# Half of the high one-hots of a node histogram as signs on ScalarE, with PSUM banks of their own, and weight loads moved to SyncE

## The diff under test

In each group of eight columns, the high parts of the first four are no longer compared on VectorE. ScalarE writes the sign of (number - high part - 0.5) for 197 numbers, a step from -1 to +1; TensorE counts these steps in two PSUM banks of their own (PS[4], PS[5]), and at the end half the difference of neighbouring entries gives the counts, which are added to those of the other banks. The other four columns stay as they were. Of the weight loads, ScalarE issues the first 16 without waiting for cleared blocks, and then makes its signs; SyncE issues all the others, and those that go into cleared blocks last.

```diff
--- before.py
+++ after.py
@@ -596,13 +596,14 @@
             for k in range(4):
                 r0 = 8 * k + 4 * g2
                 loads.append((W0S[g2 * D:(g2 + 1) * D, k, :, :], w0[r0:r0 + 4].rearrange("x i o -> i x o")))
+        into_blocks = []
         for h in range(2):
             q = slice(h * D, (h + 1) * D)
-            loads += [(bd["w1"][q, q], w1), (bd["wr"][q, q], wr_k.rearrange("f h d -> f (h d)")),
+            into_blocks += [(bd["w1"][q, q], w1), (bd["wr"][q, q], wr_k.rearrange("f h d -> f (h d)")),
                       (bd["we"][q, q], we_k.rearrange("f h d -> f (h d)")),
                       (bd["z"][q, q], wih[:, 64:128]), (bd["r"][q, q], wih[:, 0:64]), (bd["in"][q, q], wih[:, 128:192]),
-                      (bd["hz"][q, q], whh[:, 64:128]), (bd["hr"][q, q], whh[:, 0:64]), (bd["hn"][q, q], whh[:, 128:192]),
-                      (t_ws2[:, q], ws_k), (t_p3[:, q], wpre[128:192, :])]
+                      (bd["hz"][q, q], whh[:, 64:128]), (bd["hr"][q, q], whh[:, 0:64]), (bd["hn"][q, q], whh[:, 128:192])]
+            loads += [(t_ws2[:, q], ws_k), (t_p3[:, q], wpre[128:192, :])]
             for n, v in enumerate((ws_b, wr_b.rearrange("h d -> (h d)"), we_b.rearrange("h d -> (h d)"), bpre, bpost,
                                    bih[64:128], bhh[64:128], bih[0:64], bhh[0:64], bih[128:192], bhh[128:192])):
                 loads.append((t_bias[q, n:n + 1], column(v)))
@@ -628,8 +629,10 @@
         HOT_LO = [TY[k][:].rearrange("p a (b l) -> p (a b) l", l=256) for k in range(2)]
 
         def hot_hi(k, c):
-            return words((SQ, Y)[c // 4][k]).bitcast(BF16)[:, (c % 4) * HIN:(c % 4 + 1) * HIN]
+            return words((SQ, Y)[c // 4][k]).bitcast(BF16)[:, (c % 4) * 256:(c % 4) * 256 + (HIN, HIN + 1)[c < 4]]
         hist = words(G[0])[:, 0:2 * HIN].rearrange("p (a h) -> p a h", h=HIN)
+        hi_n = words(XC[1])[:, 128:128 + NB]
+        below = [big[6][:, 512 + a * 256:512 + a * 256 + HIN] for a in range(2)]
         upto = words(G[1])[:, 0:P]
         group_one, group_sum = words(G[1])[:, P:P + HIN], big[7][:, 512:512 + HIN + 1]
         last_i, lane_i, pair_i, quarter_i, half_i, row_f = (
@@ -637,6 +640,7 @@
 
         BLOCKS = ("w1", "wr", "we", "z", "r", "in", "hz", "hr", "hn")
         EARLY = 16
+        SHARE = 16
 
         def early_rows(pool, groups):
             for i in groups:
@@ -662,24 +666,34 @@
 
             @block.sync
             def _(sp):
+                for t, v in loads[SHARE:]:
+                    sp.dma_start(t, v).then_inc(sem("weights loaded"), 16)
                 sp.wait_ge(sem("blocks cleared"), len(BLOCKS))
-                for t, v in loads[::2]:
+                for t, v in into_blocks:
                     sp.dma_start(t, v).then_inc(sem("weights loaded"), 16)
 
             @block.scalar
             def _(act):
-                act.wait_ge(sem("blocks cleared"), len(BLOCKS))
-                for t, v in loads[1::2]:
+                for t, v in loads[:SHARE]:
                     act.dma_start(t, v).then_inc(sem("weights loaded"), 16)
+                act.wait_ge(sem("groups"), 6)
+                for i in range(NPAIR):
+                    if i >= 2:
+                        act.wait_ge(sem("counted"), i - 1)
+                    for c in range(4):
+                        n = 8 * i + c
+                        nc.scalar.activation(hot_hi(i % 2, c), numbers[:, 0:HIN + 1], ACT.Sign, bias=hi_n[:, n:n + 1]).then_inc(sem("steps"), 1)
 
             @block.tensor
             def _(pe):
                 for i in range(NPAIR):
-                    pe.wait_ge(sem("hot"), 16 * i + 16)
+                    pe.wait_ge(sem("hot"), 12 * i + 12)
+                    pe.wait_ge(sem("steps"), 4 * i + 4)
                     for c in range(8):
                         for a in range(2):
-                            ins = nc.tensor.matmul(PS[6 + a][:, 0:HIN], HOT_LO[i % 2][:, c, a * P:(a + 1) * P], hot_hi(i % 2, c),
-                                                   start=(i + c == 0), stop=(i == NPAIR - 1 and c == 7))
+                            count = PS[4 + a][:, 0:HIN + 1] if c < 4 else PS[6 + a][:, 0:HIN]
+                            ins = nc.tensor.matmul(count, HOT_LO[i % 2][:, c, a * P:(a + 1) * P], hot_hi(i % 2, c),
+                                                   start=(i == 0 and c % 4 == 0), stop=(i == NPAIR - 1 and c % 4 == 3))
                     ins.then_inc(sem("counted"), 1)
                 pe.wait_ge(sem("order"), 1)
                 pe.wait_ge(sem("histogram"), 2)
@@ -688,7 +702,7 @@
                 nc.tensor.matmul(PS[2][:, 0:HIN], upto, hist[:, 0, :], start=True, stop=True)
                 nc.tensor.matmul(PS[2][:, HIN:2 * HIN], upto, hist[:, 1, :], start=True, stop=False)
                 nc.tensor.matmul(PS[2][:, HIN:2 * HIN], ones[:], hist[:, 0, :], start=False, stop=True).then_inc(sem("cumulated"), 1)
-                pe.wait_ge(sem("weights loaded"), 16 * len(loads))
+                pe.wait_ge(sem("weights loaded"), 16 * len(loads + into_blocks))
                 i64 = ident[0:D, 0:D]
                 nc.tensor.transpose(PS[0][0:D, 0:64], t_we[:], i64)
                 nc.tensor.transpose(PS[0][0:D, 64:128], t_w3[:], i64)
@@ -739,17 +753,26 @@
                 dve.wait_ge(g, 2)
                 nc.vector.tensor_copy(hi_f, hi_i).then_inc(g, 1)
                 nc.vector.tensor_copy(lo_f, lo_i).then_inc(g, 1)
-                dve.wait_ge(g, 5)
+                nc.vector.tensor_scalar(hi_n, hi_i, -1.0, -0.5, ALU.mult, ALU.add).then_inc(g, 1)
+                dve.wait_ge(g, 6)
                 for i in range(NPAIR):
                     if i >= 2:
                         dve.wait_ge(sem("counted"), i - 1)
                     for c in range(8):
                         n = 8 * i + c
                         nc.vector.tensor_scalar(HOT_LO[i % 2][:, c, :], numbers, lo_f[:, n:n + 1], None, ALU.is_equal).then_inc(sem("hot"), 1)
-                        nc.vector.tensor_scalar(hot_hi(i % 2, c), numbers[:, 0:HIN], hi_f[:, n:n + 1], None, ALU.is_equal).then_inc(sem("hot"), 1)
+                        if c >= 4:
+                            nc.vector.tensor_scalar(hot_hi(i % 2, c), numbers[:, 0:HIN], hi_f[:, n:n + 1], None, ALU.is_equal).then_inc(sem("hot"), 1)
                 dve.wait_ge(sem("counted"), NPAIR)
                 for a in range(2):
-                    nc.vector.tensor_copy(hist[:, a, :], PS[6 + a][:, 0:HIN]).then_inc(sem("histogram"), 1)
+                    nc.vector.tensor_scalar(below[a], PS[4 + a][:, 0:HIN], 0.5, None, ALU.mult).then_inc(sem("below"), 1)
+                dve.wait_ge(sem("below"), 2)
+                for a in range(2):
+                    nc.vector.scalar_tensor_tensor(out=below[a], in0=PS[4 + a][:, 1:HIN + 1], scalar=0.5, in1=below[a],
+                                                   op0=ALU.mult, op1=ALU.subtract).then_inc(sem("stepped"), 1)
+                for a in range(2):
+                    dve.wait_ge(sem("stepped"), a + 1)
+                    nc.vector.tensor_tensor(hist[:, a, :], PS[6 + a][:, 0:HIN], below[a], ALU.add).then_inc(sem("histogram"), 1)
                 w = sem("where steps")
                 nc.vector.memset(group_one, 1.0).then_inc(w, 1)
                 nc.vector.memset(group_sum[:, 0:1], 0.0).then_inc(w, 1)
```

## The program it belongs to

```python
edge_index = jnp.stack([src, dst])
h = jnp.maximum(_layernorm(x, axis=-1), 0.0)
x = x + _L0_gnn_ref(h, L0_gnn_weight, src, dst, edge_type_32, L0_gnn_E_per_rel)
h = jnp.maximum(_layernorm(x, axis=-1), 0.0)
x = x + _L1_gnn_ref(h, edge_index, L1_gnn_W, L1_gnn_gamma, L1_gnn_beta)
h = jnp.maximum(_layernorm(x, axis=-1), 0.0)
x = x + _L2_gnn_ref(h, src, dst, ...)
h = jnp.maximum(_layernorm(x, axis=-1), 0.0)
x = x + _L3_gnn_ref(h, edge_attr_4, node_vec, ..., edge_index)
```

## Baseline

| what | value |
|---|---|
| median of 3 runs | 2692.39 us (2692.17 to 2694.2) |
| profiled execution, its own time | 2693.97 us |
| span of the profile | 2692.3 us |
| busy, VectorE (DVE) | 1916.8 us (71%) |
| busy, TensorE (PE) | 1890.3 us (70%) |
| busy, GpSimd (POOL) | 1579.0 us (59%) |
| busy, ScalarE (ACT) | 985.1 us (37%) |

### Profiler output for the unedited kernel

One profiled execution on the slowest core, in us unless ns is written; L12 is line 12 of the kernel. 1 busy time (PEld: TensorE's weight loads), 2 busy tenths in 40 slices (PEclk: granted clock), 3 DMA queues, 4 the chain that ended last, 5 costly groups with the idle time before them and its releaser, 6 DMA issues. The chain is left out here.

```text
span 2692.3 us, 27094 instructions
## 1 busy us (share of the span) xinstructions
PE 1890.3 (70%) x5928; PEld 934.1 (35%) x5928; DVE 1916.8 (71%) x3542; ACT 985.1 (37%) x1677; POOL 1579.0 (59%) x1463
## 2 busy tenths in 40 slices
PE   2449999997666663434655224658888699999895
PEld 1324444443444431211222112224444244444342
DVE  6947787775888874654555575967887588887773
ACT  0000000000111123434454003747677476776563
POOL 3756666774655535657776122337775257777775
PEclk9969999998777776766777556969999799999997
DMA  2124444443222212321111243313332445555441
GB/s 71 30 71 117 134 121 126 137 114 95 47 47 48 48 25 103 117 79 25 25 25 22 77 137 112 117 49 95 86 94 74 117 129 152 144 148 139 125 133 43
DMA packets 154298, 242.29 MB, mean 90 GB/s; under 512 B 45017, under 2 KB 72900, under 8 KB 153381
## 3 DMA queue, kind: packets, MB, share of 16 engines
q1 hardware_dynamic: 111870, 203.58, 24.7%
q0 software_dynamic: 38400, 37.35, 8.0%
q10 hardware_dynamic: 3958, 0.63, 0.1%
HBM read 183.38 MB, written 66.71 MB: 93 GB/s over the span
## 5 line engine op out<-in xcount | busy, mean ns | idle before, releaser
L1148 POOL DMA_INDIRECT G<-ta,ST x400 | 391.6, 979 | 221.1 <-issue 114.6
L1033 PE MATMUL ps<-big,W0S 128*128 128x512 f32 x800 | 354.6, 597 | 7.5 <-DVE big L1073 7.5
L2241 POOL DMA_INDIRECT out_dram<-XG,SCT x200 | 246.3, 1232 | 103.8 <-issue 103.5
L890 ACT ACTIVATE SQ<-XC 128x512 f32<-128x512 f32 x100 | 63.0, 630 | 537.0 <-DVE XC L885 537.0
L970 POOL DMA_INDIRECT G<-in_x_dram,ST x200 | 198.4, 992 | 86.9 <-issue 64.7
L1033 PEld LDWEIGHTS ps<-big,W0S 128*128 128x128 f32 x800 | 149.6, 192 | 178.0 <-issue 170.0
L2234 POOL DMA_INDIRECT XD<-tb,ST x120 | 140.3, 1170 | 90.6 <-ACT ST L1142 54.6
L919 DVE TENSOR_TENSOR_SCAN S<-FL,CR,ps 64x512 f32<-64x512 bf16 x100 | 127.6, 1276 | 92.0 <-PE ps L1056 90.2
L1153 PE MATMUL ps<-ident,H 128*128 128x128 f32 x300 | 59.4, 331 | 187.9 <-DVE H L906 185.0
L72 ACT ACT_TABLE_LOAD x57 | 73.1, 1283 | 320.0 <-PEq L68 316.0
L978 POOL DMA_INDIRECT XG<-in_x_dram,ST x136 | 137.5, 1011 | 78.0 <-issue 46.2
(11 more groups left out here) (454 smaller groups left out, 4914.6 us busy)
## 6 DMA issues: line engine op xcount, KB each, us to landing
ta<-XD SPq DMA_DIRECT2D x50, 256.0 KB
Y<-XD SPq DMA_DIRECT2D x50, 256.0 KB, 2.4
W0S<-ew_d SPq DMA_DIRECT2D x25, 512.0 KB
TY<-rcnt_d SPq DMA_DIRECT2D x25, 512.0 KB
ta<-in_x_dram SPq DMA_DIRECT2D x25, 500.0 KB, 5.6
tb<-in_x_dram SPq DMA_DIRECT2D x25, 500.0 KB, 6.3
G<-in_x_dram SPq DMA_DIRECT2D x50, 224.0 KB
out_dram<-XG SPq DMA_DIRECT2D x50, 224.0 KB
```

Source lines behind the costliest of these rows:

```text
L1033: ins = nc.tensor.matmul(PS[2 + 2 * h + m][:], W0S[:, g, 2 * m:2 * m + 2, :].rearrange("p l o -> p (l o)"), MASKED[h][g], start=(g == 0), ...
L1148: nc.gpsimd.indirect_dma_start(G[k][:, c, :], None, table, bass.IndirectOffsetOnAxis(ap=ST[k][:, 0, c:c + 1], axis=0)).then_inc(sem(f"{nam ...
L2241: nc.gpsimd.indirect_dma_start(out, bass.IndirectOffsetOnAxis(ap=SCT[:, k, c:c + 1], axis=0), ROW[k][:, c, :], None, bounds_check=N - 1, o ...
```

## On the chip

About level: a run takes 0.32% less time than it did.

The changed kernel takes 2683.46 us (median of 20 runs, 2674.97 to 2688.70), the kernel before 2692.21 us (20 runs). The ratio is 0.9968, with a 95% interval from 0.996 to 0.9976: 8.75 us less, with 6.5 to 10.8 us inside the interval.

A forecast was written before the change was run, and what follows sets the result against it. VectorE was taken to bound the node map; the count ends 12 us earlier, extra operations give back 1.4 us, so 2692.4 - 10.6 = 2681.8 us. Predicted 2682 us, 8 in 10 between 2677 and 2689.

The forecast's parts named there:

- The pace of a group: Node map count on VectorE: a group of eight columns falls from 3.24 us to about 2.45 us, with 12 comparisons left.
- The cost of a sign: ScalarE in the node map: 0.35 us per sign of 197 elements, four signs or 1.4 us a group, below VectorE's 2.45.
- The late start: Start of the count: ScalarE's 16 loads take 11 us to about 53 us, first group counted near 57, VectorE loses 7.5.
- A table load: On ScalarE before its first signs: a possible activation table load, included without its own size in the first group's 57 us.
- The extra operations: VectorE in the node map: six small operations in place of two copies, and the negated column, give back 1.4 us.
- The room under GpSimd: End of the stage: GpSimd's last row gather, at 129.02 us, still ends before the new end of about 137 us.
- The sum: Whole kernel: count 12 us shorter, 1.4 us given back, shift passed on by a barrier: 2692.4 - 10.6 = 2681.8 us.
- The strongest way to a slower kernel: TensorE in the count loses full clock; groups of about 3.3 us end at 134 us, about 2702 us; slower given 0.07.

## Review

### Why the prediction was right, and what was off in it

**The main cause.** In the stage that makes the node map, VectorE paced the count of edges per node. Moving 100 of its 400 comparisons to ScalarE, as signs, shortened the count from 82.73 to 71.39 us (first comparison to first read of the counts), and a barrier passed the stage's gain on to the end: 2683.46 us instead of 2692.21. With the weight loads moved but no signs the kernel took 2690.93 us, 1.0002 times the kernel before, so the moved loads are not the cause of the gain. Taking most of them off ScalarE is its condition: with the signs but the loads split as before, 40 of 81 on ScalarE, the signs started at 70.17 us instead of 51.85 and the kernel took 2701.21 us, 10.8 us over the 2690.42 us that the kernel before took beside it.

**The pace of a group: right, and slightly slower than said.** I said that a group of eight columns falls from 3.24 to about 2.45 us; the trace has 2.50 us. VectorE stays the pacing engine, busy for all of 60 to 70 us.

**The cost of a sign: right.** I estimated 0.35 us, from a 128x512 activation of 630 ns. By elements alone that row gives 0.24 us, and no row that I showed gives the rest, so the size was right but not worked out. Eight signs take 2.91 us, 0.36 us each, and four take 1.51 us, well under 2.50. One sign alone lasts 450 ns on average and overlaps the next. The Trainium skill, "ScalarE: Activation LUTs", section "What ACT_TABLE_LOAD costs", states 280 ns + 0.833 ns per element for an activation whose bias is a column of pointers, less about 93 ns back to back: as an estimate by that, a sign of 197 elements takes 444 ns alone and 351 ns in a row. The trace agrees, with 450 ns for one and 2.91 us for eight.

**The late start: right, and the largest loss.** I said that 16 loads keep ScalarE until about 53 us, that the first group is counted near 57 us, and that VectorE loses some 7.5 us. It was 51.85 us, 56.33 us and a wait of 8.13 us, in a stage that began 1.24 us earlier than in the trace from which I forecast. A table load that I had held possible there did not come; the next one stands at the start of the next stage. With all loads on SyncE the first sign came at 43.51 us and the wait was 0.51 us, so 7.6 us of the wait are due to those 16 issues: eight of 0.72 us and eight of 0.65 us. The Trainium skill, "DMA: Bandwidth & Descriptors", section "Issuing engines are not separate DMA queues", says that issuing from several engines saves only the time to start the transfers, "which is usually small relative to the DMA itself". The trace shows that time on ScalarE's side, and it is not small there: 16 issues hold for 11 us an engine on which the stage waits, and without them the counts were read 7.4 us sooner.

**The extra operations: right.** I said 1.4 us for the six small operations and the negated column. Between the first read of the counts and the scan behind it 1.19 us were added, and the negated column takes 0.26 us.

**The room under GpSimd: the step that was off.** I said that GpSimd's last row gather, issued at 129.02 us in the kernel before, still ends before the new end of about 137 us, as if there were some 8 us of room. That did no harm to the sum, since VectorE was still last, but the room was much smaller. A drain on GpSimd, a record of 5.28 us that the busy times leave out, follows the gathers: in the changed kernel it runs from 129.8 to 135.1 us, and VectorE's last operation ends at 137.2, so 2.1 us of room were left. With all loads on SyncE VectorE was done at 129.7 us, the same drain ended at 135.1 us, and the next stage started at 135.93. With all loads on SyncE and 16 of the 64 gathers left out it started at 130.22 us, right behind VectorE. So GpSimd is done some 7.8 us after its last gather is issued, and of the 8.13 us that VectorE lost at the start only 2.1 could have been had without touching the gathers.

**The sum.** I said 10.6 us less. The stage is 9.7 us shorter (9.9 from its first comparison on): the count gained 11.3 us and not 12, as a group takes 2.50 us and not 2.45. The median of the whole kernel is 8.75 us lower, with 6.5 to 10.8 us in its interval. Whether the last 1 us between stage and total is given back in later stages or is scatter between runs can't be told from an interval this wide.

**The strongest way to a slower kernel, a TensorE without its full clock throughout, did not happen.** The first groups did run slowly, as the last section shows, but eight products were back from 1.5 to 0.85 us by 58.8 us, and the granted clock stood at 1.00 (2.4 GHz) over the whole count, from 40 to 114 us.

### What to carry to other kernels

When work moves to an idle engine, ask when that engine becomes free, and not only how long its instructions take: DMA issues count as idle time in the busy shares but hold the engine, here 0.65 to 0.72 us each. Two engines in step with two buffers between them wait for the one that starts last, so move its other duties away first. And before hoping for more, look for the next engine that ends at the same barrier, and count its end from when it reaches the barrier: here GpSimd got there 7.8 us after its last issue, and 5.4 us after its data had landed.

### What the runs showed of the hardware that I had not expected

**GpSimd drains for 5 us after its row gathers have landed.** With all loads on SyncE the last gather was issued at 127.30 us and took 0.94 us, the DMA engines moved nothing from 130 us to the end of the stage, and the barrier opened for the next stage only at 135.93 us. Windows of that kernel (columns as above, the last two DMA share and GB/s):

```profile
126.00:128.00 2.00, 1.79 (x10) 1.50 (x10) 0.53 (x3) 0.00 (x0) 1.64 (x2) 0.50 0.13 32
128.00:130.00 2.00, 0.81 (x12) 0.72 (x12) 1.57 (x13) 0.00 (x0) 0.24 (x1) 0.50 0.08 17
130.00:132.00 2.00, 0.00 (x0) 0.00 (x0) 0.00 (x0) 0.00 (x0) 0.00 (x0) 0.50 0.00 0
132.00:134.00 2.00, 0.00 (x0) 0.00 (x0) 0.00 (x0) 0.00 (x0) 0.00 (x0) 0.50 0.00 0
```

The busy times are empty there, but the instructions of the line that ends the stage's block are not (duration in ns, least, median and most, then the start in us):

```profile
L651 DVEq DRAIN  x1: 719/719/719, 129.0 to 129.0; - x1
L651 POOLq COMPARE_BRANCH  x1: 43/43/43, 129.7 to 129.7; - x1
L651 POOLq DRAIN  x1: 5279/5279/5279, 129.8 to 129.8; - x1
L651 POOLq EVENT_SEMAPHORE  x2: 17/17/17, 135.2 to 135.2; - x2
```

The program lets GpSimd wait until its rows have landed, which ends at 129.7 us; then a drain lasts 5.28 us, and only after it does GpSimd signal the barrier. The drain is as long, 5279 ns, in the kernel before, where it ran from 131.6 us and VectorE hid it. With 48 gathers in place of 64 it is shorter:

```profile
L652 POOLq DRAIN  x1: 3972/3972/3972, 109.3 to 109.3; - x1
```

That is 0.083 us per gather in both, so the drain may grow with the number of gathers; two counts do not show it, and what GpSimd does in the drain stays open.

**Comparisons and gathers hold each other up.** In the changed kernel the first group of 12 comparisons, with no gather beside it, took 2.30 us (43.42 to 45.72 us). Most groups took 2.50 us, while each gather took 0.94 us. In a few the comparisons kept their pace, and there the gathers took longer:

```profile
58.51 1.00 POOL L648 DMA_INDIRECT XD<-in_x_dram,LI  x1 [0.30 <-issue]
58.62 1.06 DVE L763 TENSOR_SCALAR TY<-XC 128x256 bf16<-128x256 bf16 x5
59.82 1.05 POOL L648 DMA_INDIRECT XD<-in_x_dram,LI  x1 [0.30 <-issue]
60.91 1.26 DVE L763 TENSOR_SCALAR TY<-XC 128x256 bf16<-128x256 bf16 x5
61.18 0.94 POOL L648 DMA_INDIRECT XD<-in_x_dram,LI  x1 [0.30 <-issue]
```

The group from 58.62 us took 2.29 us beside gathers of 1.00 and 1.05 us; the next one, beside gathers of 0.94 us, took 2.48 us (to 63.39). Two gathers fall into a group, so where VectorE gives way each costs it some 0.1 us, an estimate from 2.50 and 2.30 us; this was read, not tested.

**The first products after a pause take nearly twice as long.** TensorE did nothing in the changed kernel for 19 us before its first group; its lines there are:

```profile
53.50 1.48 PE L695 MATMUL ps<-SQ,TY 128*128 128x197 bf16 x8 [19.44 <-ACT SQ L685]
54.78 1.51 PE L695 MATMUL ps<-Y,TY 128*128 128x196 bf16 x8
56.08 1.52 PE L695 MATMUL ps<-SQ,TY 128*128 128x197 bf16 x8
57.40 1.00 PE L695 MATMUL ps<-Y,TY 128*128 128x196 bf16 x8
58.77 0.85 PE L695 MATMUL ps<-SQ,TY 128*128 128x197 bf16 x8 [0.36 <-DVE Y L765]
```

Eight products take 1.5 us at first and 0.85 us from 58.77 us on, although the window from 50 to 60 us shows a granted clock of 1.00, the level of 2.4 GHz. The kernel before does the same in its first two groups (1.37 to 1.51 us for eight, then 0.85). In the changed kernel VectorE waits for the first of these groups, so this is a part of its 8.13 us. Why the products are slow at a granted clock of 1.00 stays open.
